# The output product of a group three steps behind its last values, and loads of x three tiles ahead

## The edit

The output product, the second transposition and the ternary product each get a lag larger by one, so the pipeline has 54 steps instead of 53. x is loaded three tiles ahead instead of four, so a tile still fits the 27 slots. The loads of the context stay where they were.

```diff
-LAG = dict(ln1=0, turn=1, project=5, score=13, value=14, out=19, x1t=21, ffn=21)
+LAG = dict(ln1=0, turn=1, project=5, score=13, value=14, out=20, x1t=22, ffn=22)
...
-AHEAD = 4
+AHEAD = 3
...
                 if AHEAD <= s + AHEAD < NT:
                     load_x(s + AHEAD)
-                if AHEAD <= s + C_AHEAD < NT:
+                if 4 <= s + C_AHEAD < NT:
                     load_c(s + C_AHEAD)
...
             load_x(2)
             load_c(2)
-            load_x(3)
             load_c(3)
```

## What the kernel has to compute

```python
x = x + tanh(g_xattn) * attention(layernorm(x), ctx, ctx)   # wq, wk, wv, wo with biases
x = x + tanh(g_ffn) * einsum('bsi,oi->bso', layernorm(x), ste_quantize(w) * scale)

def attention(query, key, value):          # B, L, 256
    q, k, v = (linear(t, w, b).reshape(B, L, 16, 16) for ...)
    scores = einsum('bhid,bhjd->bhij', q, k) / sqrt(16)
    ...
```

## Baseline

| | |
|---|---|
| median of 3 runs | 270.11 us (269.56 to 270.19) |
| the profiled execution's own time | 268.36 us |
| its span | 266.5 us |
| TensorE matmul busy | 227.9 us (86%) |
| VectorE busy | 176.0 us (66%) |
| GpSimd busy | 133.9 us (50%) |
| ScalarE busy | 97.3 us (37%) |

### Profiler output for the unedited kernel

One profiled execution on the slowest core, in us unless ns is written; L12 is line 12 of the kernel. 1 busy time (PEld: TensorE's weight loads), 2 busy tenths in 40 slices (PEclk: granted clock), 3 DMA queues, 4 the chain that ended last, 5 costly groups with the idle time before them and its releaser, 6 DMA issues.

```text
span 266.5 us, 7563 instructions
## 1 busy us (share of the span) xinstructions
PE 227.9 (86%) x2870; PEld 187.5 (70%) x2870; DVE 176.0 (66%) x448; ACT 97.3 (37%) x186; POOL 133.9 (50%) x302
## 2 busy tenths in 40 slices
PE   0588677999994999999999999999999279998573
PEld 0376565778873788888888888888887167875451
DVE  4556598447744586688668777755678338887372
ACT  4346235554541234433443434433333012231111
POOL 6665636633440555555555655453343324546482
PEclk9999689999999799999999999999999959999797
DMA  6578959895989298968897887779595330612411
GB/s 219 139 262 207 239 134 308 213 281 128 252 246 239 66 252 232 242 185 222 239 254 189 153 246 193 173 154 259 130 220 145 117 91 25 185 37 98 119 61 59
DMA packets 89060, 48.09 MB, mean 180 GB/s; under 512 B 71232, under 2 KB 84928, under 8 KB 89024
## 3 DMA queue, kind: packets, MB, share of 16 engines
q1 hardware_dynamic: 38272, 34.23, 45.0%
q10 hardware_dynamic: 50752, 13.37, 22.9%
HBM read 26.61 MB, written 20.97 MB: 179 GB/s over the span
## 4 chain that ended last, share of the span: by engine, by line
PE 66%; DMA 13%; DVE 8%; POOL 5%; issue 4%; ACT 2%; SPq 1%; ACTq 0%; POOLq 0%; DVEq 0%
PE p_proj L718 20%; PE p_score L666 11%; PE p_value L698 10%; PE p_out L762 8%; DMA scratch_attn<-attn_t 5%; PE p_ffn L780 5%; PE p_tr L752 4%; DMA attn_in<-scratch_attn 4%; PE p_tx L738 4%; PE p_tx L681 3%; DVE v_z L495 2%; DMA scratch_v<-nat 2%; DMA x_all<-in_x 2%; POOL ln_c L343 2%; ACT x_t L447 1%
## 5 line engine op out<-in xcount | busy, mean ns | idle before, releaser
L341 POOL TENSOR_SCALAR ln_c<-mv 128x1 f32<-128x1 f32 x64 | 14.5, 226 | 108.5 <-DVE mv L616 74.7
L473 ACT ACTIVATE probs_t<-p_tx,half_bias 128x256 f32<-128x256 f32 x64 | 26.9, 473 | 62.5 <-PE p_tx L681 62.5
L762 PE MATMUL p_out<-wo_t,attn_in 128*128 128x256 f32 x128 | 36.0, 406 | 13.4 <-DMA attn_in<-scratch_attn 13.4
L343 POOL TENSOR_TENSOR ln_c<-ln_c,neg_half 128x1 f32<-128x1 f32 x64 | 36.3, 568 | 5.3
L438 ACT ACTIVATE nat<-p_proj,bias_col 128x512 f32<-128x512 f32 x48 | 33.6, 700 | 14.4 <-PE p_proj L718 8.2
L666 PE MATMUL p_score<-k_z,q_z 128*32 128x64 f32 x1024 | 37.0, 297 | 0.0
L698 PE MATMUL p_value<-v_z,probs_t 128*32 128x68 f32 x1024 | 36.5, 295 | 0.4 <-ACT probs_t L473 0.4
L762 PEld LDWEIGHTS p_out<-wo_t,attn_in 128*128 128x128 f32 x128 | 22.9, 200 | 16.4 <-DMA attn_in<-scratch_attn 14.2
L447 ACT ACTIVATE x_t<-p_tx 128x256 fp32r<-128x256 f32 x32 | 12.3, 383 | 59.5 <-PE p_tx L738 59.5
L666 PEld LDWEIGHTS p_score<-k_z,q_z 128*32 128x32 f32 x1024 | 28.5, 143 | 5.6 <-issue 2.7
L698 PEld LDWEIGHTS p_value<-v_z,probs_t 128*32 128x32 f32 x1024 | 30.4, 126 | 1.1 <-ACT probs_t L473 0.6
(11 more groups left out here) (83 smaller groups left out, 354.4 us busy)
## 6 DMA issues: line engine op xcount, KB each, us to landing
x_all<-in_x SPq DMA_DIRECT2D x32, 128.0 KB, 3.2
scratch_q<-nat ACTq DMA_DIRECT2D x16, 256.0 KB, 4.2
scratch_k<-nat ACTq DMA_DIRECT2D x16, 256.0 KB, 3.3
q_z<-scratch_q SPq DMA_DIRECT2D x16, 256.0 KB, 4.6
scratch_v<-nat ACTq DMA_DIRECT2D x16, 256.0 KB, 4.1
k_z<-scratch_k SPq DMA_DIRECT2D x64, 64.0 KB, 3.8
v_z<-scratch_v SPq DMA_DIRECT2D x32, 128.0 KB, 2.7
scratch_attn<-attn_t SPq DMA_DIRECT2D x8, 512.0 KB, 4.2
```

Of the source, the lines that this page charges most:

```text
L343: nc.gpsimd.tensor_tensor(c[:, 1:2], c[:, 0:1], neg_half[:, :], ALU.pow).then_inc(chain, 1)
L473: act.activation(probs_t[:, e % 2, :, half, :], p_turn.rearrange("p (k i) -> p k i", i=HEADS), ACT.Exp, bias=half_bias[:, half:half + 1]). ...
L762: last = pe.matmul(p_out[:, 0:D], attn_in[:, g % 2, kc, q * P:q * P + P], wo_t[:, kc * D:(kc + 1) * D], start=(kc == 0), stop=(kc == KC - 1))
```

## Measured

New time over old: 0.943, so faster.

The changed kernel takes 254.56 us (median of 4 runs, 253.48 to 254.78) where the kernel before takes 269.84 us (4 runs, 269.05 to 270.19). The ratio is 0.943, with a 95% interval of 0.9394 to 0.9465. The profiled execution took 254.71 us, with a span of 252.9 us.

A forecast was written before the change was run, and what follows sets the result against it. TensorE bounds the middle, standing still 13.4 us in three waits for attention; 3.9 + 1.5 + 4.3 + 0.5 + 1.5 - 1.5 = 10.2 us gave 260 us, put at 260.8 for other engines' waits, range 257.0 to 266.5.

The forecast's parts named there:

- First group: Output product of the first group: its 3.86 us wait for attention should go, plus 1.5 us of slow products behind it.
- Sixth group: Output product of the sixth group: 4.3 of the 6.63 us wait go, about 2.3 stay; slow products give back 0.5.
- Last group: Last group's 2.95 us wait: the extra step's products, 1 to 2 us of work, fill it; 1.5 us of gain.
- Given back: Loss of 1.5 us for a longer tail and transfers meeting others; waits for other engines moved 260 to 260.8 us.
- The way to a slower kernel: x load behind SyncE's attention wait comes late for layer norm, stalling each group's step: 272 us; slower by over 0.3%: 0.04.

## Looking back

### Why the prediction was right in its mechanism and too small in its size

It forecast 260.8 us, between 257.0 and 266.5; the kernel took 254.56 us, a gain of 15.3 us where 9.3 were forecast. The main cause is the one that it named. TensorE, almost fully busy in the middle of the kernel, stood still three times for a group's attention to come back from DRAM scratch, 13.4 us in all; with one step more between the last values and the output product 0.6 us of that is left. Two runs show the cause. With the longer lag alone, and x loaded as early as before wherever slots allow, the kernel took 254.34 us. With the lags untouched and only the write of the attention issued ahead of the reads of v, which shortens the same round trip, it took 259.76 us, and its waits fell from 13.4 to 5.7 us.

Term by term, against two profiled executions of the kernel before, of 268.36 and 270.57 us (first / second). A step is one turn of the pipeline; in the kernel before, the first group's output product stands in step 19 and the sixth group's in step 39:

**First group, forecast 3.9 us of wait and 1.5 us of slow clock: 5.7 / 6.4 us measured.** The wait was 3.86 / 3.88 us. The rest is the clock that TensorE was granted behind it, and it was longer than counted. By the windows of steps 19 and 39, first in the second execution of before, then after (length, busy time of PE, PEld, DVE, ACT and POOL with counts, granted clock, DMA share, GB/s):

```profile
80.59:92.09 11.50, 7.62 (x81) 5.84 (x81) 4.27 (x11) 1.43 (x3) 2.13 (x6) 0.70 0.68 185
207.81:219.17 11.36, 5.76 (x78) 4.62 (x77) 4.41 (x12) 1.58 (x5) 2.30 (x5) 0.66 0.45 131
```

```profile
80.47:84.70 4.23, 4.23 (x77) 3.54 (x77) 2.84 (x7) 1.44 (x3) 1.56 (x3) 1.00 0.81 219
199.70:204.02 4.32, 4.16 (x78) 3.40 (x77) 3.75 (x11) 1.24 (x4) 2.30 (x5) 1.00 0.53 183
```

Step 39 has the same products in both kernels: 5.76 us of TensorE before, 4.16 after, at a granted clock of 0.66 against 1.00. In step 19 the difference of 3.39 us in TensorE's time holds 0.86 us for an output product that the changed kernel has one step later, and 2.5 us of slow clock (1.9 in the first execution).

**Sixth group, forecast 4.3 us of wait and 0.5 us of slow clock, with "about 2.3" to stay: 8.1 / 7.0 us measured, 0.31 us stayed.** This is the step that failed first. It took the wait of one trace, 6.63 us, and subtracted one step, 4.31 us, as though the round trip would take as long again. In that trace the time from the write's issue to the issue of the dependent read was 5.76 us; in the second execution it was 4.75 us, and in the changed kernel 3.61 us, by SyncE's timeline there:

```profile
197.31 2.00 SPq L267 DMA_DIRECT2D v_z<-scratch_v  x4
199.35 0.57 SPq L272 DMA_DIRECT2D scratch_attn<-attn_t  x1
202.96 1.01 SPq L280 DMA_DIRECT2D attn_in<-scratch_attn  x2
```

6.63 less 4.31 less the 2.15 us of the shorter write is 0.17 us, close to the 0.31 measured. So the extra step removed the 4.3 us that were forecast, and the rest of the wait went because the write was shorter, which the prediction did not foresee. With the write as in the second execution about 1.3 us would have stayed (5.60 less 4.31, an estimate). The packet times in the last section point to why the write was shorter: a packet of 16 KB of instructions ran in the middle of the write in the kernel before, and at its end in the changed one. No run moved that packet by itself. The slow clock behind the wait, 1.44 us in either trace (the step's length less its wait, less the 4.32 us it takes after), had been counted as 0.5 and should have gone with the wait.

**Last group, forecast 1.5 us, since the extra step's products fill its wait: right.** The products of one step now stand behind the last values, where they fill the wait that was there. With one step more again, the output product four steps behind, the same work was taken out a second time, 0.86 and 0.68 us, and there was no wait left to put it in: the tail, from the last tile's scores on, grew from 31.2 to 34.4 us and the kernel took 255.69 us.

**Given back, forecast 1.5 us for a longer tail and for transfers that meet others, and 0.9 us more for waits of other engines: nothing of it was there.** The tail is 31.42 us against 31.16 / 31.95; the steps from 22 to 38 take 103.34 us against 103.33 / 103.37. These two terms, 2.4 us put at a loss that was not there, with the sixth group's make up most of the 6 us by which the forecast fell short. The measured terms of the three groups add up to 15.3 / 15.0 us, where the medians differ by 15.3.

**The way to a slower kernel, x late for the layer norm at 272 us: did not happen.** With x loaded three tiles ahead and the old lags the kernel took 269.69 us, against 270.19 in the same session.

What made the round trip longer than two steps was not the transfers alone, but also the order of issue. In the trace before, the sixth group's attention was transposed at 200.98 us, but its write was issued at 205.08, because SyncE stood in front of it waiting for v to be written. With the write moved ahead it was issued at 196.94 us, 0.02 us behind the transposition, and that group's wait fell to 2.10 us. The write itself was shorter there too, 3.5 us from its issue to its landing instead of 5.7, and no run separates the two.

### What to carry to other kernels

When one engine is the bound and waits for a round trip at a few places, count the whole step, the wait and the slow clock behind it, and not the wait alone: in the second trace of before, the two steps with the early waits shrank by 14.3 us, of which 9.5 were waits, 4.0 slow clock and 0.9 a product that moved a step on. A lag of one step more buys this once; the next costs a step of the tail. Look at the issue queue before the pipeline: swapping the order of two issues made the kernel 10.4 us faster with no extra step, where the change gave 15.3.

### What the runs showed of the hardware

The write of 512 KB to scratch, issued behind the same v reads in the sixth group's step, led to the dependent read after 5.76, 4.75 and 4.92 us in the three executions with the lag of two steps (the kernel before twice, and with the loads of x alone), and after 3.61, 3.70 and 3.44 us in those with three or four (the change, the lag alone, the fourth step). Near its end in the first trace of before almost nothing moved. The window row of that stretch:

```profile
208.00:211.00 3.00, 0.18 (x2) 0.00 (x0) 1.50 (x4) 0.38 (x1) 0.91 (x2) 1.00 0.04 14
```

The write was reported at 210.82 us, with the 16 DMA engines at a mean share of 0.04 for nearly 3 us before. The Trainium skill, page "DMA: Bandwidth & Descriptors", section "Why a DMA increments its semaphore by 16 and not by 1", says that up to 16 engines finish a transfer independently and the semaphore counts them, so that the last one decides. The row agrees with a late last piece.

The packet times of the traces point to what made it late. In the first trace of before a packet of 16 KB that the profile counts as instruction (queue q8, 23 of them in the kernel) ran from 207.25 to 208.51 us, 2.2 us behind the write's issue. All but nine of the 4 KB packets of the write and of the v reads had ended by 208.2 us; these nine ran one behind the other, the first from 208.50 to 208.94 us, the last until 210.36. In the second execution the instruction packet ended at 209.89 us and such a chain ran from 209.88 to 211.48; with the loads of x alone it ended at 210.82 and the chain ran from 210.80 to 212.41. With the longer lags it began 2.65 us (the change), 2.74 us (the lag alone) and 3.34 us (four steps) behind the write's issue, when the last 4 KB packet had ended or was within 0.5 us of its end, and no such chain is there. With the write issued first, none began between the issue and the landing of either early write. So the late piece looks like the share of the one DMA engine that the instruction packet held. The records do not name the engine of a packet, and no run moved the instruction packet by itself: this is read from times, not tried.

The granted clock was 0.50 (the lower of its two levels, 1.2 GHz) in the four matmuls of the output product behind the waits of 3.88 and 5.60 us in the second execution of before, which took 2.07 us instead of the 1.03 us at 1.00 (2.4 GHz). It stayed there through the projection that followed the first group's product, 3.12 us against 1.74 after. The window rows of that stretch (the last three figures are the granted clock, the DMA share and GB/s):

```profile
87.16:89.20 2.04, 2.04 (x5) 1.67 (x6) 0.00 (x0) 0.00 (x0) 0.00 (x0) 0.50 0.85 273
89.20:92.00 2.80, 2.80 (x9) 1.92 (x7) 1.60 (x5) 0.00 (x0) 1.20 (x4) 0.51 0.02 5
```

In the first execution of before the products behind the 3.86 us wait took 1.54 us: step 19 was 0.7 us shorter there with the same wait.
